# Attention quads written out instead of looped, value matmuls without a copy, and a fourth slot of rows

**Profiler page.** The page is one execution under the profiler, slowest core; times in us unless marked ns, Lnnn a source line. Parts: engine busy times, 40 slices in busy tenths (PEclk is TensorE's granted clock), DMA queues, the critical chain, the costliest instruction groups (busy, mean ns, idle before and its releaser), DMA issues.

```text
span 810.0 us, 13464 instructions
## 1 busy us (share of the span) xinstructions
PE 769.9 (95%) x4792; PEld 547.9 (68%) x4792; DVE 448.6 (55%) x617; ACT 358.3 (44%) x701; POOL 40.7 (5%) x73
## 2 busy tenths in 40 slices
PE   4999999999999988999998999999899999999998
PEld 3788887888878745455554545454378788888886
DVE  4743365454777587876665556672047634454343
ACT  2433324343266302665555555668724433323231
POOL 3100010000222200000000000000012000000000
PEclk9999999999999965999888787999999999999999
DMA  8223523221043786160606060601001232322341
GB/s 296 79 78 117 233 81 115 78 98 57 1 156 127 256 137 98 14 99 11 105 9 101 5 103 12 99 2 44 2 1 39 79 117 78 106 89 85 111 129 52
DMA packets 32193, 70.79 MB, mean 87 GB/s; under 512 B 11380, under 2 KB 20468, under 8 KB 31684
## 3 DMA queue, kind: packets, MB, share of 16 engines
q1 hardware_dynamic: 32144, 70.11, 32.0%
HBM read 56.60 MB, written 12.06 MB: 85 GB/s over the span
## 4 chain that ended last, share of the span: by engine, by line
PE 82%; DMA 7%; DVE 4%; ACT 3%; SPq 3%; issue 1%; ACTq 0%; DVEq 0%
PE ring_ps L562 12%; PE ring_ps L564 12%; PE ring_ps L563 12%; PE bank L751 8%; PE bank L562 7%; PE bank L563 6%; DMA rows<-bias_scr 6%; PE bank L564 6%; PE bank L737 6%; PE ring_ps L690 5%; DVE maxp L1176 3%; PE bank L741 2%; PE ring_ps L697 2%; SPq L461 2%; ACT probs L961 2%
## 5 line engine op out<-in xcount | busy, mean ns | idle before, releaser
L961 ACT ACTIVATE probs<-bank 128x512 f32<-128x512 f32 (+3 forms) x366 | 161.3, 496 | 143.7 <-PE bank L741 92.6
L1176 DVE TENSOR_REDUCE maxp<-ring_ps 128x2 f32<-128x1024 f32 (+4 forms) x153 | 171.5, 1159 | 75.2 <-PE ring_ps L697 41.7
L562 PE MATMUL ring_ps<-xnT_hi,gu_hi 128*128 128x512 f32 x352 | 140.5, 399 | 3.7 <-DVE xnT_lo L1014 3.2
L564 PE MATMUL ring_ps<-xnT_hi,gu_lo 128*128 128x512 f32 x352 | 140.0, 398 | 0.0
L563 PE MATMUL ring_ps<-xnT_lo,gu_hi 128*128 128x512 f32 x352 | 139.8, 397 | 0.0
L737 PE MATMUL bank<-rows 54*128 54x512 f32 (+3 forms) x366 | 130.6, 434 | 1.7 <-ACT probs L961 1.4
L690 PE MATMUL ring_ps<-rows 52*128 52x512 f32 (+3 forms) x384 | 115.1, 479 | 16.8 <-DMA rows<-bias_scr 6.8
L737 PEld LDWEIGHTS bank<-rows 54*128 54x128 f32 x366 | 62.3, 198 | 72.2 <-ACT probs L961 57.9
L751 PE MATMUL bank<-probs,v_quad 128*32 128x512 f32 (+3 forms) x768 | 88.5, 535 | 3.3 <-ACT oT L945 2.1
L1055 DVE TENSOR_TENSOR hid<-ring_ps,silu 128x512 f32<-128x512 f32 x44 | 30.4, 691 | 100.7 <-PE ring_ps L564 95.2
L886 ACT ACTIVATE hid_hi<-hid 128x512 fp32r<-128x512 f32 x44 | 27.8, 633 | 129.2 <-DVE hid L1055 129.2
(11 more groups left out here) (92 smaller groups left out, 878.4 us busy)
## 6 DMA issues: line engine op xcount, KB each, us to landing
raw<-w_ffn SPq DMA_DIRECT2D x44, 768.0 KB, 4.3
qk_scr<-parts SPq DMA_DIRECT2D x4, 2048.0 KB, 7.0
rows<-qk_scr SPq DMA_DIRECT2D x28, 256.0 KB
rows<-qk_scr SPq DMA_DIRECT2D x36, 128.0 KB
raw_qkv<-w_qkv SPq DMA_DIRECT2D x1, 3072.0 KB, 11.2
v_quad<-v_aug SPq DMA_DIRECT2D x8, 336.0 KB, 11.2
x_tok<-x SPq DMA_DIRECT2D x8, 256.0 KB, 5.4
y<-x_tok SPq DMA_DIRECT2D x8, 256.0 KB, 3.6
```

Of the source, the lines that this page charges most:

```text
L562: pe.matmul(dst, a_hi, b_hi, start=start, stop=False)
L564: return pe.matmul(dst, a_lo, b_hi, start=False, stop=stop)
L961: act.activation(probs[:, u % 3, h, 0:width], bank_b(s, u, h)[0][:, 0:width], ACT.Exp).then_inc(probs_done, 1)
L1176: dve.reduce_max(dst, src, AX_X).then_inc(ring_a_used, 1)
```

**Starting point.**

- median of 3 runs: 806.97 us (804.38, 806.97, 815.24)
- the profiled execution, own time: 811.76 us
- its span: 810.0 us
- mean granted TensorE clock: 0.955
- TensorE, VectorE, ScalarE busy: 95%, 55%, 44% of the span
- granted clock in 40 slices of 20.25 us, tenths: 9999999999999965999888787999999999999999
- copies `v_quad<-v_aug`: 8 of 336 KB, 11.2 us from issue to landing

**Task.**

```python
x = x + 0.5 * ffn(layernorm(x), W_gate, W_up, W_down)     # hidden width 1376
x = x + attn(layernorm(x), ...)
x = x + 0.5 * ffn(layernorm(x), W_gate, W_up, W_down)

# attn
qkv = clip(x @ w_qkv.T, -8, 8); q, k, v = split(qkv)
q, k = layer_norm(q, q_w, q_b), layer_norm(k, k_w, k_b)
scores = einsum('bqhd,bkhd->bhqk', q, k) * 16 ** -0.5 + slope[h] * (key - query)   # key <= query only
attn = einsum('bhqk,bkhd->bqhd', softmax(scores), v)
return attn @ w_out.T
```

**Modification.** Steps 1 to 6 are written out on TensorE, ScalarE and VectorE, so every wait is on a constant. The value matmuls read `v_aug`; `v_quad`, its loads and their semaphores are gone. Its place goes to a fourth slot of rows. The load of quad `s + 2` waits for the values of quad `s - 2` instead of quad `s - 1`.

```diff
-SLOTS = 3
+SLOTS = 4
...
-        rows = place("rows", [P, SLOTS, 2, 2, S], F32R, B)
+        rows = [place(f"rows{i}", [P, 2, 2, S], F32R, where)
+                for i, where in enumerate((B, B + 16 * KB, B + 32 * KB, xnT_at))]
         probs = place("probs", [P, 3, QH, HALF], F32, B + 48 * KB)
-        v_quad = place("v_quad", [P, SLOTS, NT, QH * VC + HD], F32, xnT_at)
...
-            for g in range(SLOTS - 1):
-                load_v(g)
             for s in range(NQ):
                 move_max(s)
                 if s + 2 < NQ:
-                    if s > 0:
-                        sp.wait_ge(pv_done, NG * s)
+                    if s + 2 >= SLOTS:
+                        sp.wait_ge(pv_done, NG * (s + 3 - SLOTS))
                     load_rows(s + 2)
-                    load_v(s + 2)
...
                 for h in range(QH):
+                    c = ((s + u // NG) * QH + h) * VC
                     ins = pe.matmul(o_ps[VW * h:VW * (h + 1), q0 - b * HALF:HALF],
-                                    v_quad[:, slot, kt, h * VC:h * VC + VW], probs[:, u % 3, h, 0:(b + 1) * HALF - q0],
+                                    v_aug[:, kt, c:c + VW], probs[:, u % 3, h, 0:(b + 1) * HALF - q0],
                                     start=kt == 0, stop=u % NG in HALF_END)
...
-            loop_turn = [None, 0, 0]
-            step(-1, SLOTS - 1, -1)
-            step(0, 0, 0)
-            with pe.Fori(0, (NQ - 2) // SLOTS) as i:
-                for c in range(SLOTS):
-                    loop_turn[:] = [i, (2 + c) // SLOTS + 1, (1 + c) // SLOTS + 1]
-                    step(i * SLOTS + (1 + c), (1 + c) % SLOTS, 1)
-            step(NQ - 1, (NQ - 1) % SLOTS, NQ - 1)
-            step(NQ, NQ % SLOTS, NQ)
+            for s in range(-1, NQ + 1):
+                step(s)
```

More of the change, by code:

```diff
@@ L163, in use_base @@
 def use_base(s):
[L165 to L172, removed]
+    return sum(n_uses(r) for r in range(-1, s))
 def macaron_block(nc, x_in, w_ffn, w_qkv, w_out, ln_w, ln_b, ident_in, steps_in, mask_in, floor_in,
@@ L326, in macaron_block @@
         rows_in = [sem(f"rows_in{i}") for i in range(SLOTS)]
-        v_in = [sem(f"v_in{i}") for i in range(SLOTS)]
         max_out = sem("max_out")
@@ L363, in unit_a @@
         def unit_a(s, k):
-            if isinstance(s, int) and s >= NQ - 1:
+            if s >= NQ - 1:
                 return 0, 1
@@ L372, in bank_b @@
             m, last = QH * (u + LAG) + h, QH * NG
-            if isinstance(s, int) and s == NQ - 1:
+            if s == NQ - 1:
                 return wide_b[m % len(wide_b)], RING if m < RING else None if m < len(wide_b) else len(wide_b)
             ago = RING
-            if isinstance(s, int) and s == NQ and m < RING:
+            if s == NQ and m < RING:
                 ago = m + 1 + (last - 1 - m % RING) % len(wide_b)
@@ L387, in use_of @@
             k = 0
-            for place in steps_of(s if isinstance(s, int) else 1):
+            for place in steps_of(s):
                 for uses in place:
@@ L460, in load_rows @@
                             src = qk_scr[n, c, part:part + length].rearrange("p (d h) t -> (p d) h t", d=HD)
-                            sp.dma_start(rows[row:row + length * HD, slot, c, :, tok].bitcast(F32),
+                            sp.dma_start(rows[slot][row:row + length * HD, c, :, tok].bitcast(F32),
                                          src[:, heads, tok]).then_inc(landed, 16)
@@ L464, in load_rows @@
                         end = a * RG + (ROW_MAX, N_ROWS)[c]
-                        sp.dma_start(rows[row:end, slot, c, :, tok].bitcast(F32),
+                        sp.dma_start(rows[slot][row:end, c, :, tok].bitcast(F32),
                                      bias_scr[c][g, a][:, :, tok]).then_inc(landed, 16)
@@ L482, in _ @@
                 sp.wait_ge(parts_out[j], 16 * NT // 4)
-            def load_v(g):
-                sp.dma_start(v_quad[:, g % SLOTS, :, :],
-                             v_aug[:, :, g * QH * VC:(g + 1) * QH * VC + HD]).then_inc(v_in[g % SLOTS], 16)
             def move_max(g):
@@ L494, in move_max @@
                 for a in range(2):
-                    dst = rows[a * RG + ROW_MAX:a * RG + N_ROWS, g % SLOTS, 0, :, :].bitcast(F32)
+                    dst = rows[g % SLOTS][a * RG + ROW_MAX:a * RG + N_ROWS, 0, :, :].bitcast(F32)
                     sp.dma_start(dst, max_scr[g % 2, :, a].rearrange("p j t c -> p j (t c)")
@@ L657, in project_v @@
                             pe.wait_ge(rows_early, 16 * n_rows_dma)
-                        ring_a_use(-1, k, early[k], None, 0)
+                        ring_a_use(-1, k, early[k], 0)
                     ins = three_pass(v_ps[t % V_LEAD][:, :], xnT_hi[:, dt, cols], xnT_lo[:, dt, cols],
@@ L690, in max_unit @@
                         ins = pe.matmul(ring_ps[:, 2 * r + a, i * width:(i + 1) * width],
-                                        rows[own, slot, 0, j, t * P:(t + 1) * P],
-                                        rows[own, slot, 1, j, half * HALF:half * HALF + width],
+                                        rows[slot][own, 0, j, t * P:(t + 1) * P],
+                                        rows[slot][own, 1, j, half * HALF:half * HALF + width],
                                         start=True, stop=not diag)
@@ L699, in max_unit, with ring_a_use @@
                 return ins
-            def ring_a_use(s, k, use, slot, next_slot):
+            def ring_a_use(s, k, use, next_slot):
                 kind, what = use
@@ L736, in scores @@
                 own, j = slice(h % 2 * RG, h % 2 * RG + N_ROWS), h // 2
-                ins = pe.matmul(ps[:, 0:width], rows[own, slot, 1, j, kt * P:(kt + 1) * P],
-                                rows[own, slot, 0, j, q0:q0 + width], start=True, stop=not diag)
+                ins = pe.matmul(ps[:, 0:width], rows[slot][own, 1, j, kt * P:(kt + 1) * P],
+                                rows[slot][own, 0, j, q0:q0 + width], start=True, stop=not diag)
                 for k in range(2 if diag else 0):
@@ L742, in scores, with values @@
                 ins.then_inc(ring_b_done, 1)
-            def values(s, u, slot):
+            def values(s, u):
                 b, kt, q0, diag = KEY_GROUPS[u % NG]
@@ L775, in out_project, with step @@
                 ins.then_inc(proj_done, 1)
[L777 to L781, removed]
+            def step(s):
+                if s < NQ - 1:
+                    pe.wait_ge(rows_in[(s + 1) % SLOTS], 16 * n_rows_dma * ((s + 1) // SLOTS + 1))
                 k = 0
-                for p, place in enumerate(steps_of(kind)):
+                for p, place in enumerate(steps_of(s)):
@@ L784, in step @@
                     u = p - LAG
-                    active = kind >= 0 and u in groups_of(kind)
-                    behind = kind > 0 and (active or u == 0) or active and u > 0
+                    active = s >= 0 and u in groups_of(s)
+                    behind = s > 0 and (active or u == 0) or active and u > 0
                     for h in range(QH):
                         for use in place[h]:
-                            if kind >= 0 or k >= EARLY:
-                                ring_a_use(s, k, use, slot, next_slot)
+                            if s >= 0 or k >= EARLY:
+                                ring_a_use(s, k, use, (s + 1) % SLOTS)
@@ L792, in step @@
                             k += 1
                         if h == QH - 1 and behind:
-                            if u == 1 and kind < NQ:
-                                v_wait(s, slot)
-                            values(s, u - 1, (slot if u > 0 else slot - 1) % SLOTS)
+                            if s == 0 and u == 1:
+                                pe.wait_ge(v_clipped, NT)
+                            values(s, u - 1)
                         if active:
                             if u == 0 and h == 0:
-                                max_wait(s, slot)
@@ L800, in step @@
-                            scores(s, u, h, (slot if u >= 0 else slot - 1) % SLOTS)
-                    if kind == NQ and u in (-2, -1):
+                                pe.wait_ge(max_in[s % SLOTS], 32 * (s // SLOTS + 1))
+                            scores(s, u, h, (s if u >= 0 else s - 1) % SLOTS)
+                    if s == NQ and u in (-2, -1):
                         attn_turn(u + 2)
-                    if kind == NQ and u == 1:
+                    if s == NQ and u == 1:
                         out_project(0)
[L807 to L828, removed]
@@ L942, in read_outputs @@
                 act.wait_ge(pv_done, s * NG + (HALF_END[b] + 1))
-                if not (isinstance(s, int) and s == 0):
+                if s > 0:
                     act.wait_ge(ring_a_done, use_of(s, ("out", b)))
@@ L951, in attn_round, with step @@
                                ACT.Copy).then_inc(aT_hi_done, 1)
-            def step(s, kind):
-                for u in groups_of(kind):
+            def step(s):
+                for u in groups_of(s):
```

(13 more changed lines are left out.)

**Estimate beforehand.** TensorE was taken as the limit in the eight head quads. Gaps of 10.0 us and clock falls of 17.0 us made 27 us from the profiled execution, taken as about 25 from 807.0: 782 us, range 774 to 793.

**Outcome.** Run time went down by 3.6%.

The kernel after takes 781.3 us (median of ten runs, 779.9 to 798.8), the kernel before 812.3 us over the ten runs that stand beside them. The ratio is 0.964 (95% interval 0.960 to 0.968): faster by 3.6%. The ratio is of fast runs; the run of 798.8 us was a slow one, at a mean granted clock of 0.949 where the other nine have 0.978 to 0.982. The profiled execution took 782.8 us against 811.8 us.

What follows compares the result with a forecast made beforehand.

Steps and rivals of the forecast that it cites:

- The gaps, 10.0 us: In the looped quads, TensorE's idle time goes: 6.8 us behind row transfers and 3.2 us where the loop turns.
- The falls of the clock, three of 5.65 us: Behind three waits of TensorE in the looped quads the granted clock falls; without waits it holds, saving 17.0 us.
- The size of a fall: Between two row landings: 39.2 us with a clock fall, 33.5 us without, so a fall costs about 5.65 us.
- the sum of 27 us: Whole saving from the profiled execution: 10.0 us of TensorE idle time plus 17.0 us of clock falls.
- The base: Starting time 807.0 us, its median run 4.8 us shorter than the profiled one, so about 25 us is saved.
- The copies end nothing: The eight copies of values share the queue with the row loads but end nothing; no saving counted for removing them.
- The way to a slower end: Written-out code fetched with a 3.2 us gap and a 5.65 us fall in six quads: 833 us, chance 0.03.

**Why the prediction was right, and where its sizes were off.**

The main cause of the measured outcome: the rows of the next quad, which used to land 1.3 to 2 us after TensorE had run out of work, now land some 10 to 12 us ahead of need, and with the gaps the falls of TensorE's clock to half are gone from these steps (a mean of 0.83 before and 1.00 now in three windows of 40 us). Over the steps that were looped this took 29.3 us out of 208.1 us in the two profiles, the whole difference of their spans.

- **The gaps, 10.0 us.** The forecast was that TensorE's idle time behind the row transfers (6.8 us) and at the loop's turn (3.2 us) goes in full, because the load of a row slot starts sooner and the loop is gone. It did: neither wait is left. With the start of the load alone put back as late as it was, all five gaps returned, 6.3 us in sum, and the kernel took 804.7 us instead of 781.3. With the loops alone written out on the old kernel the ratio was 0.993: the turn's gap went, but the rows were as late there as elsewhere, 10.3 us in sum.
- **The falls of the clock, three of 5.65 us.** The forecast was that the clock holds once the gaps are gone. In three 40 us windows its mean rose from 0.83 to 1.00. That the falls hang on the gaps was argued before and is shown now: with eight throw-away matmuls in each late gap, and the rows landing as late as ever, the kernel's median went from 815.5 to 797.8 us, the median of the mean granted clock from 0.948 to 0.975, and the profile shows 1.00 over 330 to 500 us where the kernel without them shows 0.95. The Trainium skill, in "TensorE: Matmul & The Clock Gate", Part 1, has the half clock as the default that activity releases; the filled gaps (1.00 against 0.95) agree.
- **The size of a fall was nearly right, and a small term was missing.** A fall was taken as 39.2 us less 33.5 us between two landings, 5.65 us. By the markers, 29.3 us less the 10.0 us of gaps leaves 19.3 us, but not all of it is falls: a step of the old kernel with a gap and no fall took 31.9 us beside its gap, the steps of the new one 31.5 us. These 0.3 to 0.4 us in each of five steps with a gap were counted at nothing; what they are is not shown. With them taken off, an estimate of 5.8 to 5.9 us is left for each of the three falls. So the sum of 27 us was 2 us short, most of it by that term.
- **The base was off, and the close hit is luck.** The forecast took 807.0 us, the median of three runs, as the middle and counted one fall fewer for it. Over ten runs the median of before was 812.3 us, about that of the profiled execution (811.8 us), so no fall was to be taken off. The saving was forecast as 25 us and by the medians is 31 us. A base 5 us too low and a saving 6 us too small cancel: the forecast was 782 us, the measured time 781.3 us.
- **The copies end nothing.** With all eight put back into the new kernel it took 781.4 us. Where the rows come late, something may hang on them: with the load late, the copies away and four slots the five gaps summed to 6.3 us (804.7 us), with the load late, the copies there and three slots to 10.3 us (815.5 us). That is under 1 us a quad in the gaps, and which of the two differences makes it is not shown.
- **The way to a slower end,** a gap of issue in every written-out quad, did not come: no wait of that kind stands in the steps of the new kernel, nor of the old one with only its loops written out. The turn of the loop does cost: with the load of the old kernel begun by one wait sooner (behind the last scores of the quad that holds the slot, not its last values), the wait for rows was gone, and the gap of 2.7 us at the turn and one fall remained; that took 790.2 us, against 802.4 us of the old kernel on the same chip.

Open is what decides whether the clock falls behind a given gap; its length alone does not. In the profile of the old kernel it fell behind gaps of 1.60, 1.96 and 3.18 us and not behind those of 1.30 and 1.97 us. With the load put back late it fell behind the four gaps of 1.0 to 1.8 us and not behind the one of 0.3 us; in the profile of the kernel with only its loops written out it stayed up behind four gaps of 1.5 to 2.3 us and fell behind the one of 2.7 us. Open, too, is what TensorE does in the turn's gap. The Trainium skill, in "Runtime: NRT & Kernel Launch", Instruction fetch mechanics, says that a taken branch can force a fetch of code before the engine goes on. The trace agrees in part: in both profiles with a turn, a packet of 16 KB on the queue of instructions starts within 0.2 us of the end of TensorE's last matmul (437.1 us in the old kernel, 424.0 us with its load moved). But it ends 1.6 to 1.7 us before TensorE goes on, and the profile does not say for which engine it is, so that this fetch makes the gap is not shown.

**What to carry to other kernels.**

A short, repeated gap on TensorE is to be priced with what the clock does behind it: here 10 us of idle time stood for 29 us. Read the granted clock by window beside the waits, and look for the earliest point at which the buffer is really free (here the last reader of the slot was the scores, not the values), since a transfer that is late by 2 us needs only 2 us. Take the middle of a spread of runs from more than three when the clock falls in some of them.

**What the runs showed of the hardware.**

- The clock fell to 0.50 behind gaps of 1.0 to 3.2 us, in the looped steps for some 10 to 17 us each time (an estimate from windows of 4 us), although TensorE was busy for 4.00 of 4.00 us in the windows between; behind other gaps of 0.3 to 2.3 us it did not fall. The times of the kernels with gaps spread (799.2 to 830.8 us for the written-out loops), while the kernel after with the copies put back stayed within 779.8 to 782.9 us in four runs.
- Extra work can make a kernel faster: 48 matmuls whose results are thrown away brought 17.7 us by the medians (815.5 to 797.8 us; ten runs and four).
- The turn of a loop with three quads in its body left TensorE idle for 2.7 and 3.2 us after its last matmul, with no wait in the profile to put it down to.
